# Second attention: full-array TensorE operations split over two 64-row tiles

**Profiler page.** How to read it: one execution, slowest core, us unless ns; L and a number is a source line. 1 busy time by engine, 2 the same in 40 slices (tenths; PEclk the granted TensorE clock), 3 DMA queues, 4 the chain that set the end, 5 groups by cost and what they waited for, 6 DMA issues and landing times. The chain is left out here.

```text
span 1514.7 us, 55309 instructions
## 1 busy us (share of the span) xinstructions
PE 1453.8 (96%) x17642; PEld 1143.0 (75%) x17642; DVE 1181.1 (78%) x3338; ACT 1057.0 (70%) x2581; POOL 966.3 (64%) x1160
## 2 busy tenths in 40 slices
PE   6999999999999899979999999999999999998998
PEld 4455555555554699959899999989998999997997
DVE  5788888888889388878778787878887888864666
ACT  2577777778778788847677777777777777773332
POOL 5555656656562277777777787788778877852222
PEclk9799999999999999979999999999999999999999
DMA  5454454545544001222322222222222222201111
GB/s 143 130 140 135 140 140 129 140 129 140 143 128 111 22 32 34 74 68 71 91 69 70 90 77 80 70 88 79 80 70 84 81 79 70 82 17 35 62 62 52
DMA packets 174124, 133.93 MB, mean 88 GB/s; under 512 B 13787, under 2 KB 145126, under 8 KB 174054
## 3 DMA queue, kind: packets, MB, share of 16 engines
q1 hardware_dynamic: 172512, 132.18, 30.0%
q10 hardware_dynamic: 1542, 0.86, 0.2%
HBM read 64.82 MB, written 55.05 MB: 79 GB/s over the span
## 5 line engine op out<-in xcount | busy, mean ns | idle before, releaser
L987 DVE TENSOR_REDUCE shifts<-bank 128x2 bf16<-128x512 f32 x1024 | 682.6, 687 | 143.5 <-PE bank L1133 142.8
L918 ACT ACTIVATE probs<-bank 128x512 f32<-128x512 f32 x1024 | 580.0, 596 | 111.7 <-PE bank L1119 105.8
L1081 PE MATMUL bank<-values,probs 64*128 64x129 f32 x8192 | 579.5, 277 | 0.9 <-DVE o_even L944 0.7
L1081 PEld LDWEIGHTS bank<-values,probs 64*128 64x128 f32 x8192 | 530.5, 189 | 20.3 <-issue 4.4
L1133 PE MATMUL bank<-stack 48*128 48x256 bf16 x2048 | 371.2, 276 | 21.4 <-DVE shifts L987 15.7
L1119 PE MATMUL bank<-stack 49*128 49x256 bf16 x2048 | 372.1, 274 | 8.1 <-ACT probs L918 2.7
L718 POOL TENSOR_TENSOR values<-mix,v_in 128x1024 f32<-128x1024 f32 x128 | 302.2, 2362 | 0.0
L1119 PEld LDWEIGHTS bank<-stack 49*128 49x128 bf16 x2048 | 163.9, 95 | 139.6 <-ACT probs L918 90.1
L727 POOL TENSOR_TENSOR o_odd<-o_odd,scaled 128x256 f32<-128x256 f32 x224 | 163.3, 729 | 131.4 <-ACT scaled L841 128.4
L841 ACT ACTIVATE scaled<-bank,recips 128x128 f32<-128x128 f32 x448 | 138.6, 360 | 93.3 <-DVE recips L971 93.2
L1133 PEld LDWEIGHTS bank<-stack 48*128 48x128 bf16 x2048 | 156.1, 96 | 43.6 <-DVE shifts L987 28.7
(11 more groups left out here) (165 smaller groups left out, 2177.7 us busy)
## 6 DMA issues: line engine op xcount, KB each, us to landing
stack<-score_parts SPq DMA_DIRECT2D x64, 512.0 KB, 4.2
stack<-score_parts SPq DMA_DIRECT2D x256, 96.0 KB
score_parts<-parts SPq DMA_DIRECT2D x253, 64.0 KB, 2.1
score_parts<-parts SPq DMA_DIRECT2D x128, 96.0 KB, 2.4
score_parts<-parts SPq DMA_DIRECT2D x64, 192.0 KB, 2.3
x_in_f<-x_all SPq DMA_DIRECT2D x64, 128.0 KB, 2.0
score_parts<-parts SPq DMA_DIRECT2D x64, 128.0 KB, 2.2
x_in<-in_L_attn_x SPq DMA_DIRECT2D x32, 128.0 KB, 2.2
```

Of the source, the lines that this page charges most:

```text
L918: act.activation(probs[:, s % RING, :, :].rearrange("p t n -> p (t n)"), s2[s % 2][:, :], ACT.Exp, scale=scale).then_inc(exp_done, 1)
L987: dve.tensor_reduce(shifts[:, :, hf, col], s1_bank(s)[:, :].rearrange("p (t n) -> p t n", t=TILES), op=ALU.max, axis=AX.X, negate=True).th ...
L1081: return pe.matmul(pv_bank(h)[:, q * (D + 1):(q + 1) * (D + 1)], probs[rows, h % RING, t, q * P:(q + 1) * P], values[b.odd][rows, t, h, :] ...
```

**Starting point.**

- median of 3 runs: 1514.56 us (1513.92 to 1516.4)
- the profiled execution, its own time: 1516.91 us
- its span: 1514.7 us, mean clock 0.984
- busy in the span: TensorE (PE): 1453.8 us, 96%
- TensorE weight loads (PEld): 1143.0 us, 75%
- VectorE (DVE): 1181.1 us, 78%
- ScalarE (ACT): 1057.0 us, 70%
- GpSimd (POOL): 966.3 us, 64%

**Computes.**

```python
h = _layernorm(x, ln_g, ln_b)
kv = h @ W_kv
qk, v = jnp.split(kv, 2, axis=-1)            # 16 heads of 8 features; q and k are the same
scores = jnp.einsum('bhqd,bhkd->bhqk', qk, qk)
a1 = jax.nn.softmax(scores, axis=-1)
a1 = jnp.einsum('gh,bhqk->bgqk', W_x, a1)    # heads mixed
o1 = jnp.einsum('bhij,bhjd->bhid', a1, v)
o1 = o1.transpose(0, 2, 1, 3).reshape(b, n, dims)
x = _layernorm(x + o1 @ W_out)
```

**Change tried.** In steps 1, 9, 11 and 13 of the second attention (where this and the next batch are both under way) each full-array operation becomes two with 64 rows, one for each tile. A projection accumulates its two halves in PSUM. A turn is two matmuls with a 64x64 block of the identity, each of which writes 64 columns. The lower halves stand early in the step, the upper ones late, and the products and scores of the step are issued between them in a new order; ahead of the upper halves TensorE waits for the end of the lower tile's last score. The shifts are turned by a matmul into f32, not by a transpose into bf16. ScalarE does the copies of the turned blocks behind the exponential of their step, and VectorE adds the residual in step 12 instead of 11, ahead of the row maximum.

```diff
--- before.py
+++ after.py
@@ -820,7 +820,8 @@
             act.wait_ge(shifts_in_psum, b.number() * 2 + (hf + 1))
 
             wait(act, shifted[hf], b.number() * 16)
-            act.activation(shift_rows[hf][:, :], m0[:, :].bitcast(BF16)[0:half_heads, SHIFTS_AT:SHIFTS_AT + TOK], ACT.Copy).then_inc(shift_rows_ready, 1)
+            turned_shifts = m0[:, :].bitcast(BF16)[0:half_heads, SHIFTS_AT:SHIFTS_AT + TOK] if first else m0[0:half_heads, TOK:2 * TOK]
+            act.activation(shift_rows[hf][:, :], turned_shifts, ACT.Copy).then_inc(shift_rows_ready, 1)
 
         def take_heads(b, r):
 
@@ -891,21 +892,17 @@
                     act.activation(v_in[:, :, :].rearrange("p t d -> p (t d)"), m0[:, TOK:2 * TOK], ACT.Copy).then_inc(v_taken, 1)
                 if s == 13 and first and on(0):
                     take_heads(i, 0)
-                if s == slots.ot + (1 if first else 0) and on(-1):
+                if first and s == slots.ot + 1 and on(-1):
                     act.wait_ge(ot_in_psum, times(i, -1, n))
                     act.activation(o_t[:, :], m1[:, 0:TOK], ACT.Copy).then_inc(ot_ready, 1)
-                if s == slots.shifts0 and on(1):
+                if first and s == slots.shifts0 and on(1):
                     shift_rows_out(i.plus(1), 0)
-                if s == slots.xt + (1 if first else 0) and on(slots.xt_ahead):
+                if first and s == slots.xt + 1 and on(slots.xt_ahead):
                     b = i.plus(slots.xt_ahead)
                     act.wait_ge(xt_in_psum, times(i, slots.xt_ahead, n))
 
-                    if first:
-                        wait(act, x_v_ready, times(i, 2, n))
-                        act.activation(x_t[b.odd][:, :], m0[:, 0:TOK], ACT.Copy).then_inc(xt_ready, 1)
-                    else:
-                        act.activation(x_t[b.odd][:, :], m1[:, 0:TOK], ACT.Identity, scale=core.cols[:, 8:9],
-                                       bias=core.cols[:, 9:10]).then_inc(xt_ready, 1)
+                    wait(act, x_v_ready, times(i, 2, n))
+                    act.activation(x_t[b.odd][:, :], m0[:, 0:TOK], ACT.Copy).then_inc(xt_ready, 1)
                 if not first and s % 2 and on(0 if s > 4 else -1):
                     scale_head(i if s > 4 else i.plus(-1), (s - 4) % HEADS)
                 if on(0):
@@ -917,6 +914,16 @@
                         wait(act, pv_done, i.number() * HEADS + (s + 1 - RING))
                     act.activation(probs[:, s % RING, :, :].rearrange("p t n -> p (t n)"), s2[s % 2][:, :], ACT.Exp,
                                    scale=scale).then_inc(exp_done, 1)
+                if not first and s == slots.ot and on(-1):
+                    act.wait_ge(ot_in_psum, times(i, -1, n))
+                    act.activation(o_t[:, :], m1[:, 0:TOK], ACT.Copy).then_inc(ot_ready, 1)
+                if not first and s == slots.shifts0 and on(1):
+                    shift_rows_out(i.plus(1), 0)
+                if not first and s == slots.xt and on(slots.xt_ahead):
+                    b = i.plus(slots.xt_ahead)
+                    act.wait_ge(xt_in_psum, times(i, slots.xt_ahead, n))
+                    act.activation(x_t[b.odd][:, :], m1[:, 0:TOK], ACT.Identity, scale=core.cols[:, 8:9],
+                                   bias=core.cols[:, 9:10]).then_inc(xt_ready, 1)
                 if not first and s == slots.shifts1 and on(0):
                     shift_rows_out(i, 1)
                 if not first and s == slots.q and on(slots.q_ahead):
@@ -1006,7 +1013,7 @@
                         sum_head(b, h)
                 if first and s == slots.q + 1 and on(slots.q_ahead):
                     rotate(i, 0, slots.q_ahead)
-                if first and s == slots.out and on(-1):
+                if s == (slots.out if first else slots.out + 1) and on(-1):
                     add_residual(i)
                 if on(1):
                     max_of_head(i.plus(1), s)
@@ -1014,8 +1021,6 @@
                     rotate(i, 1, slots.k_ahead)
                 if first and s in (slots.heads, slots.heads + 1) and on(-1):
                     scale_heads(i, s - slots.heads)
-                if not first and s == slots.out and on(-1):
-                    add_residual(i)
                 if s == (slots.out + 1) % HEADS and on(-slots.stats_lag):
                     k = -slots.stats_lag
                     wait_apart(dve, y_ready, times(i, k, n))
@@ -1050,9 +1055,40 @@
             pe.wait_ge(max_done, b.number() * HEADS + half_heads * (hf + 1))
             for t in range(TILES):
                 to = SHIFTS_AT + t * P
-                last = pe.transpose(m0[:, :].bitcast(BF16)[0:half_heads if first else P, to:to + P], shifts[:, t, hf, :],
-                                    core.ident_bf[:, :])
+                if first:
+                    last = pe.transpose(m0[:, :].bitcast(BF16)[0:half_heads, to:to + P], shifts[:, t, hf, :], core.ident_bf[:, :])
+                else:
+                    last = pe.matmul(m0[:, TOK + t * P:TOK + (t + 1) * P], shifts[:, t, hf, :], core.ident_bf[:, :],
+                                     start=True, stop=True)
             last.then_inc(shifts_in_psum, 1)
+
+        def shifts_half_turned(b, hf, half, t):
+
+            if half == 0 and t == 0:
+                pe.wait_ge(max_done, b.number() * HEADS + half_heads * (hf + 1))
+            rows = slice(half * TILE_ROWS, (half + 1) * TILE_ROWS)
+            to = TOK + t * P + half * TILE_ROWS
+            turn = pe.matmul(m0[:, to:to + TILE_ROWS], shifts[rows, t, hf, :], core.ident_bf[rows, rows], start=True, stop=True)
+            if half == 1 and t == TILES - 1:
+                turn.then_inc(shifts_in_psum, 1)
+
+        def half_turned(at, source, half, t):
+
+            rows = slice(half * TILE_ROWS, (half + 1) * TILE_ROWS)
+            to = at + t * P + half * TILE_ROWS
+            return pe.matmul(m1[:, to:to + TILE_ROWS], source[rows, t, :], core.ident[rows, rows], start=True, stop=True)
+
+        def half_projected(at, left, right, half, t):
+
+            rows = slice(half * TILE_ROWS, (half + 1) * TILE_ROWS)
+            return pe.matmul(m1[:, at + t * P:at + (t + 1) * P], left[rows, t * P:(t + 1) * P], right[rows, :],
+                             start=(half == 0 and t == 0), stop=(half == 1), skip_group_check=True)
+
+        def q_half_projected(b, half):
+
+            rows = slice(half * TILE_ROWS, (half + 1) * TILE_ROWS)
+            return pe.matmul(m1[:, 0:TOK], core.w1_qk[rows, :], x_t[b.odd][rows, :], start=(half == 0), stop=(half == 1),
+                             skip_group_check=True)
 
         def products_by_group(b, g):
 
@@ -1142,6 +1178,141 @@
                     second_score(i, s, t)
                 if on(1):
                     first_score(i.plus(1), s, t)
+
+        def rows_with_others(i, on, s):
+
+            def lower(k):
+                if on(0 if s >= 2 else -1):
+                    lower_product(i if s >= 2 else i.plus(-1), (s - 2) % HEADS, k)
+
+            def upper(k):
+                if on(0 if s >= 3 else -1):
+                    upper_product(i if s >= 3 else i.plus(-1), (s - 3) % HEADS, k)
+
+            def lower_score(t):
+                first_score(i.plus(1), s, t)
+
+            def upper_score(t):
+                second_score(i, s, t)
+
+            def lower_half_is_done():
+                pe.wait_ge(max_in_psum, i.plus(1).number() * HEADS + (s + 1))
+
+            if s == slots.shifts1:
+                pe.wait_ge(shift_rows_ready, i.number() * 2 + 1)
+                wait(pe, v_taken, times(i, 1, n))
+                wait(pe, xt_ready, times(i, 2, n))
+                shifts_half_turned(i, 1, 0, 0)
+                upper_score(0)
+                shifts_half_turned(i, 1, 0, 1)
+                upper_score(1)
+                if on(slots.q_ahead):
+                    q_half_projected(i.plus(slots.q_ahead), 0)
+                upper(0)
+                upper(1)
+                lower_score(0)
+                upper(2)
+                lower_score(1)
+                lower(0)
+                upper(3)
+                lower(1)
+                lower_half_is_done()
+                if on(slots.q_ahead):
+                    q_half_projected(i.plus(slots.q_ahead), 1).then_inc(qk_in_psum, 1)
+                lower(2)
+                shifts_half_turned(i, 1, 1, 0)
+                lower(3)
+                shifts_half_turned(i, 1, 1, 1)
+            if s == slots.ot:
+                wait(pe, part0_ready, times(i, 2, n))
+                wait(pe, shift_rows_ready, times(i, 0, n) * 2)
+                wait(pe, v_taken, times(i, 1, n))
+                wait(pe, y_ready, times(i, -2, n))
+                pe.wait_ge(pv_taken, (i.number() * half_heads + (BESIDE // 2 + 1)) * TILES)
+                shifts_half_turned(i.plus(1), 0, 0, 0)
+                upper_score(0)
+                shifts_half_turned(i.plus(1), 0, 0, 1)
+                upper_score(1)
+                if on(-1):
```

(82 more changed lines are left out.)

**Effect.** Change in run time: -0.44%.

The median went from 1514.26 us (20 executions, 1511.97 to 1517.9) to 1508.61 us (20 executions, 1498.8 to 1530.23); the ratio is 0.9956 with a 95% interval of 0.9934 to 0.9977. It leaves out three executions above 1526 us. So the change gains 0.4%, 6 us, where 39 us were forecast. More telling than the median is the spread. Before, 20 executions lay within 6 us. After, they lie in groups: six at 1498.8 to 1502.0 us, eight at 1508.1 to 1512.2, three at 1518.3 to 1519.8, three at 1526.1 to 1530.2. The profiled execution of the changed kernel took 1500.45 us and belongs to the first group.

A forecast was written before the change was run, and what follows sets the result against it. TensorE was taken to bound the second attention: 3.9 us of full-array work a batch less 2.1 to 2.6 as half pairs, less 0.3 coming back, leaves 1.25; over 31 batches 39 us, so 1514.6 - 39 = 1476 us, range 1461 to 1498.

The forecast's parts named there:

- the price of the half pairs: Second attention's full-array work as half pairs: 2.1 to 2.6 us a batch against about 3.9, at 0.22 us a product pair.
- I take off 0.3 us: 1.25 us a batch remain: Of 1.3 to 1.8 us of joins saved a batch, 0.3 us comes back, leaving 1.25 us over 31 batches.
- what comes back: 0.3 us a batch lost to the mid-step wait, later scores and the residual moved just before TensorE needs its bank.
- TensorE sets the pace in the second attention: From 880 to 1098 us TensorE was busy for all 218.00 us, VectorE for 176.80, with the clock at 1.00.
- The output projection as two half pairs: Output projection and v, two pairs of f32 half products each, were to cost 0.9 us together, at 0.22 a pair.
- its join: Joins between full-array and half-array work in the second attention: 1.3 to 1.8 us a batch in all can go.
- the same prices: Per batch: output projection and v 0.9 us, q 0.45, half transposes of o and x 0.5 to 0.9, shifts 0.2 to 0.4.
- That wait: Residual (0.41 us) moves behind a reciprocal and a sum just before TensorE needs its bank; within the 0.3 us taken off.
- The rival: TensorE waits for VectorE 0.5 us in each of four long steps, 2.0 against 1.55 gained; near 1529 us; slower 0.09.

**Why the prediction was wrong.**

The direction was right, the size was not: 1476 us forecast, 1508.61 measured, 39 us of gain against 6. Of the 33 us between them, 24 were missing in the steps of every batch, and about 8 went to a stop of TensorE.

**Main cause of what was measured: the split gave 0.47 us a batch and not 1.25.** Where nothing stops, the batch period of the second attention went from 21.76 to 21.29 us; over 31 batches that is 14.6 us, and the kernel takes about 1500 us. Most of it comes from one step. Each batch is 16 steps, four of which held full-array work. Over a plain step, the one with the output projection (11) cost 0.89 us before and 0.45 after, and the one with the q/k projection (1) 1.11 and 0.92; but the one with the attention output turned (9) went from 0.79 to 0.94, and the one with v and the turned input (13) from 1.07 to 1.17. With step 11 alone split, the kernel took 1504.56 us at a period of 21.40 us.

**The second cause: stops of TensorE, which the prediction did not have.** 14 of 20 executions lie in groups 8 to 10 us apart above a first group near 1500 us. A profile of such an execution shows the branch of TensorE's loop taking 4.64 us where it takes 0.21 us otherwise, with two blocks of instructions fetched in that time and seven more during the next pass of the loop, TensorE standing still for 3.97 and 1.24 us, and then some 6 us at the half granted clock; its 21 periods took 8.1 us longer than the same 21 of a profile without a stop. The median execution, at 1508.6 us, has the place of one stop: 14 us of gain less 8. With VectorE's residual put back into step 11, and the rest of the change kept, the same stop came four times in 500 us and the kernel took 1544.0 us. That the stop is an instruction fetch at the loop's branch is shown by these two profiles; that each group is one stop more rests on one profile and on the groups' distance. Why the loop is fetched again is open. The prediction looked at the busy time of the engines and at waits, and no view of the kernel before has such a stop in the second attention.

The Trainium skill, "Runtime: NRT & Kernel Launch", section "Instruction fetch mechanics", says that TensorE's instruction memory takes 2048 instructions, that it is refilled in blocks of 16 KiB, 256 instructions each, and that a taken branch whose target is not in the current window of two pages forces a fetch before execution goes on. The trace agrees on the blocks (nine transfers moved 0.15 MB, 16 KB each) and on the place, the loop's branch. On how often it does not: the loop is longer than two such blocks, and yet ten of eleven branches took 0.21 us with no block moved. In the trace a pass of two batches has 1469 TensorE instructions before and 1568 after (weight loads, matmuls, waits and register work), so both would fit into 2048; with 128 instructions more in the loop of the kernel before, 1598 a pass, there was no stop in eight timed executions. Length alone is therefore not shown to be the reason, though the whole change was not run beside that kernel on the same chip.

**The step of the sum that failed: the price of the half pairs (two 64-row operations for one full-array operation) in steps 1, 9 and 13, and with it "I take off 0.3 us: 1.25 us a batch remain".** The forecast gave 2.1 to 2.6 us a batch to all half pairs, and 0.3 us to what comes back, 2.65 us together; the traces have 3.45 (21.29 less sixteen plain steps, 17.84). By part:

- TensorE sets the pace in the second attention, at full clock: right, it is busy 218.00 us of 218 before and after.
- The output projection as two half pairs was priced at 0.45 us and cost 0.45; its join, the time lost between full-array and half-array work, about 0.45 us, is gone. The idea of the change holds in that step. The Trainium skill, "TensorEngine Tiling (Array Packing)", section "Key Properties", says that a change of tiling mode drains the engine; step 11 agrees with that, by 0.44 us saved where full-array work left the step, but steps 9 and 13, which full-array work left too, got longer.
- By the same prices step 1 (q, half of the shifts) was to cost 0.55 to 0.65 us and cost 0.92; step 9 (the turned o, half of the shifts) 0.35 to 0.65 and cost 0.94; step 13 (v, the turned x) 0.7 to 0.9 and cost 1.17. Each is 0.3 us or more above the price's middle, 1.1 us together, and 0.3 us had been set aside. With step 9 whole again and the other three split, the period was 21.18 us and the kernel took 1499.3 us.
- What the half turns of o and x have in that is partly known. Each half is two matmuls with two weight loads of 188 ns, where a whole turn of x was one with a load of 142 ns. As half transposes (one load of 138 ns each), with one score of step 13 moved ahead of them, the period was 21.00 in place of 21.29 us and the kernel took 1492.5 us. Of that 0.23 us lies in step 13, and nothing in step 9 (3.18 us for steps 8 to 10, 3.17 with the f32 matmuls). So the loads of the turns do not explain step 9, and in step 13 their share is not separated from that of the moved score.
- What comes back was put at 0.3 us. The order of ScalarE and VectorE alone costs 0.19 us: with no step split the period was 21.95 us and the kernel took 1520.4 us, since TensorE's weight loads waited about 0.36 us in each batch for the late residual ahead of v. That wait had been named in the forecast, with too little room left for others. The wait in the middle of step 13 shows in a gap of 0.21 us where 0.11 is usual; its cost in all four steps was not isolated.
- The rival, that late scores and the late residual give back the whole gain, did not come about: 0.19 us a batch, not 2.0.

The range, 1461 to 1498 us, had no room for this even without a stop: executions of the first group took 1497.7 to 1503 us, at its upper end and above. What makes steps 1 and 9 as long as they are stays open.

**What to carry to other kernels.**

Measure a split step by step, and do not carry one step's gain over to the others: the output projection cut into two accumulating halves kept its cost and lost its join of 0.44 us, while the two steps in which the attention output and the input are turned got 0.15 and 0.10 us longer. Change one step first (here the projection), as the order that goes with a change can cost by itself (here 0.19 us a batch). When a tuned loop suddenly has executions in groups some us apart, look at the instruction queue and at the loop's branch in a profile of the upper group before looking at waits between engines.

**What the runs showed of the hardware.**

- TensorE can lose the instructions of a running loop: the loop's branch took 4.64 us in place of 0.21, nine blocks of 16 KB were fetched anew in 45 us, TensorE stood still for 4.0 and 1.2 us, and then had 0.50 of the clock for about 6 us; 8.1 us in all in one kernel and 10 us in another, there in every sixth batch. Only the TensorE program of the whole change had this, but it did not on every chip: none in four executions on one, six of eight above the time of an execution without a stop on another.
- An edit on VectorE alone (where the residual is added), with TensorE's program the same, made the batch period between stops 0.19 us shorter and the kernel, with four such stops in 500 us, 2.1% slower than the one before the change.
- A weight load of 64 rows took 188 ns ahead of an f32 matmul and 138 ns ahead of an f32 transpose of the same block; one of all 128 rows ahead of a transpose of the input took 142 ns. Half the rows did not make the load shorter.
